# A graph stack on one core: half of the first stage's products as high and low parts, a quarter of its column sums on GpSimd

## What was changed

The second row tile of every pair is now handled as the passes do it: ScalarE's row sum writes the high part, VectorE subtracts it to get the low part in place, and TensorE takes three fp32r matmuls in the place of one. `x` is split into high and low in three portions early in the stage. GpSimd adds the first tile of every second pair (16 of 64 tiles) to a column sum of its own, VectorE the other 48; VectorE's sum now lies in SBUF, no longer in PSUM. Each sweep has its own four PSUM banks, and the scales and residual rows of a sweep are worked on while the next sweep, or the first chunk of the passes, goes on. The loads of the constants move from ScalarE's queue to GpSimd's, the first pair and `x` are loaded in smaller portions.

```diff
-        junk = scr[:, 0]
+        rs, ys, ns, nz = (tmp_r[:, i] for i in range(4))
+        agg_s = tmp_x[:, 0].rearrange("p t d -> p (t d)")
+        rp = tmp_x[:, 1]
+        xr = tmp_x[:, 2:4]
+        junk = tmp_r.rearrange("p i t d -> p (i t d)")
+        col_s = (scr[:, 0], scr[:, 2])
         out_s = scr[:, 1]
-        col_s = scr[:, 2]
+        col_p = tmp_x.rearrange("p i t d -> p (i t d)")
...
+        def pair_tile(n, t):
+            return ring[:, n % FR, t * OC:(t + 1) * OC]
+        SPLIT = [i for i in range(2 * NO)]
+        def is_split(i, t):
+            return t == 1 and i in SPLIT
+        def split_high_buf(i):
+            b = SPLIT.index(i) % 2
+            return flat(high_ring[:, HIGH - 1]) if b else flat(xs1[:, 1, NT // 2:NT, :])
+        def split_low_buf(i):
+            part = OT * (i % FR) + 1
+            return flat(low_ring[:, part] if part < RAW else high_ring[:, part - RAW])
+        X_PARTS = (slice(0, OT), slice(OT, 4 * OT), slice(4 * OT, 8 * OT), slice(8 * OT, NT))
+        X_SPLIT = {1: slice(0, 4 * OT), 3: slice(4 * OT, 8 * OT), 6: slice(8 * OT, NT)}
+        POOL_PAIRS = [i for i in range(2 * NO) if i % 2]
...
-            first = FR * OT
             rows = x.rearrange("(t p) d -> p t d", p=P)
-            sp.dma_start(x0[:, 0:first, :], rows[:, 0:first, :]).then_inc(x0_in[0], 16)
-            for sweep in range(2):
-                for n in range(NO):
-                    if sweep == 0 and n == 1:
-                        sp.dma_start(x0[:, first:NT, :], rows[:, first:NT, :]).then_inc(x0_in[1], 16)
-                    sp.wait_ge(o_pe, sweep * NO + n + 1)
-                    sp.wait_ge(o_act, sweep * (OT * NO) + OT * (n + 1))
-                    sp.wait_ge(o_dve, sweep * NO + n + 1)
-                    src = adj[n * OT * P:(n + 1) * OT * P, sweep * OC:(sweep + 1) * OC]
-                    sp.dma_start(ring[:, n % FR, :].rearrange("p (t c) -> p t c", t=OT),
-                                 src.rearrange("(t p) c -> p t c", p=P)).then_inc(loaded[n % FR], 16)
-            done = 2 * NO + FR - FR // 2
-            sp.wait_ge(o_pe, done)
-            sp.wait_ge(o_act, OT * done)
-            sp.wait_ge(o_dve, done)
+            def load_x(part):
+                sp.dma_start(x0[:, X_PARTS[part], :], rows[:, X_PARTS[part], :]).then_inc(x0_in[part], 16)
+            load_x(0)
+            for i in range(2 * NO):
+                sweep, n = divmod(i, NO)
+                sp.wait_ge(o_pe, i + 1)
+                sp.wait_ge(o_act, OT * (i + 1))
+                sp.wait_ge(o_dve, i + 1)
+                if i >= FR:
+                    wait_some(sp, o_pool, len([j for j in POOL_PAIRS if j <= i - FR]))
+                src = adj[n * OT * P:(n + 1) * OT * P, sweep * OC:(sweep + 1) * OC]
+                if i == 0:
+                    for t in range(OT):
+                        sp.dma_start(pair_tile(i, t), src[t * P:(t + 1) * P, :]).then_inc(first_in[t], 16)
+                    load_x(1)
+                else:
+                    sp.dma_start(ring[:, i % FR, :].rearrange("p (t c) -> p t c", t=OT),
+                                 src.rearrange("(t p) c -> p t c", p=P)).then_inc(loaded[i % FR], 16)
+                if i in (3, 4):
+                    load_x(i - 1)
...
+            def messages(i):
+                sweep, n = divmod(i, NO)
+                for t in range(OT):
+                    u = n * OT + t
+                    out = [psum[:, 4 * sweep + c, :] for c in range(OC // CH)]
+                    if sweep == 0 and u in [part.start for part in X_PARTS]:
+                        pe.wait_ge(x0_in[[part.start for part in X_PARTS].index(u)], 16)
+                    landed(pe, i, t)
+                    tile = pair_tile(i, t)
+                    if is_split(i, t):
+                        high, low = split_high_buf(i), split_low_buf(i)
+                        if sweep == 0:
+                            pe.wait_ge(x0_low, len([k for k in X_SPLIT if X_SPLIT[k].start <= u]))
+                        pe.wait_ge(o_act, OT * (FR + i) + t + 1)
                         for c in range(OC // CH):
-                            last = nc.tensor.matmul(psum[:, c, :], x0[:, n * OT + t, :],
-                                                    tile[:, t, c * CH:(c + 1) * CH],
-                                                    start=(n + t == 0), stop=(n == NO - 1 and t == OT - 1))
-                    last.then_inc(o_pe, 1)
+                            nc.tensor.matmul(out[c], xs0[:, 0, u, :], high[:, c * CH:(c + 1) * CH], start=False, stop=False)
+                        for c in range(OC // CH):
+                            nc.tensor.matmul(out[c], xs0[:, 1, u, :], high[:, c * CH:(c + 1) * CH], start=False, stop=False)
+                        pe.wait_ge(o_low, SPLIT.index(i) + 1)
+                        for c in range(OC // CH):
+                            last = nc.tensor.matmul(out[c], xs0[:, 0, u, :], low[:, c * CH:(c + 1) * CH],
+                                                    start=False, stop=(u == NT - 1))
+                    else:
+                        for c in range(OC // CH):
+                            last = nc.tensor.matmul(out[c], x0[:, u, :], tile[:, c * CH:(c + 1) * CH],
+                                                    start=(u == 0), stop=(u == NT - 1))
+                last.then_inc(o_pe, 1)
+            def degrees(sweep):
                 pe.wait_ge(ident_ready, 4)
+                pe.wait_ge(o_col, sweep + 1)
+                pe.wait_ge(o_pool, len([j for j in POOL_PAIRS if j < NO * (sweep + 1)]))
+                pe.wait_ge(o_copied, 4 * sweep + 1)
+                for t in range(NT // 2):
+                    nc.tensor.matmul(psum[:, 4 * sweep, t:t + 1], col_s[sweep][:, t * P:(t + 1) * P], ones[:, :],
+                                     start=True, stop=False)
+                    last = nc.tensor.matmul(psum[:, 4 * sweep, t:t + 1], col_p[:, t * P:(t + 1) * P], ones[:, :],
+                                            start=False, stop=True)
+                last.then_inc(o_mm, 1)
+            def out_rows(sweep):
                 pe.wait_ge(consts, 16 * N_CONSTS)
-                pe.wait_ge(o_copied, sweep * 5 + 1)
-                for t in range(NT // 2):
-                    last = nc.tensor.matmul(psum[:, 4, t:t + 1], col_s[:, t * P:(t + 1) * P], ones[:, :],
-                                            start=True, stop=True)
-                last.then_inc(o_mm, 1)
                 pe.wait_ge(o_scale, sweep + 1)
                 for bank in range(4):
-                    pe.wait_ge(o_copied, sweep * 5 + bank + 2)
+                    pe.wait_ge(o_copied, 4 * sweep + bank + 1)
                     for t in range(TPC):
                         cut = slice((bank * TPC + t) * P, (bank * TPC + t + 1) * P)
-                        last = nc.tensor.matmul(psum[:, 4 + bank, t * D:(t + 1) * D], out_s[:, cut], w_out_s[:, :],
-                                                start=True, stop=True)
+                        last = nc.tensor.matmul(psum[:, 4 * sweep + bank, t * D:(t + 1) * D], out_s[:, cut],
+                                                w_out_s[:, :], start=True, stop=True)
                     last.then_inc(o_mm, 1)
+            for i in range(2 * NO):
+                messages(i)
+                if i == NO + 2:
+                    degrees(0)
+                if i == NO + 4:
+                    out_rows(0)
...
@@ -463,6 +537,10 @@
             for T in range(TILES):
                 c, g = divmod(T, NG)
                 multiply(T)
+                if T == 1:
+                    degrees(1)
+                if T == 3:
+                    out_rows(1)
...
+            def split_x(k):
+                part = X_SPLIT[k]
+                ve.wait_ge(x0_high, list(X_SPLIT).index(k) + 1)
+                nc.vector.tensor_tensor(xs0[:, 1, part, :], x0[:, part, :], xs0[:, 0, part, :].bitcast(fp32),
+                                        ALU.subtract).then_inc(x0_low, 1)
+            sums = [Steps(ve, dve_step, sweep * SWEEP_STEPS) for sweep in range(2)]
+            def column_sums(i):
+                sweep, n = divmod(i, NO)
+                steps, col = sums[sweep], col_s[sweep]
+                for t in range(OT):
+                    landed(ve, i, t)
+                    if t == 0 and i in POOL_PAIRS:
+                        pass
+                    elif n * OT + t == 1:
+                        steps.inc(nc.vector.tensor_tensor(col, pair_tile(i, 0), pair_tile(i, 1), ALU.add))
+                    elif n * OT + t > 1:
+                        steps.wait()
+                        steps.inc(nc.vector.tensor_tensor(col, col, pair_tile(i, t), ALU.add))
+                if i in SPLIT:
+                    ve.wait_ge(o_act, OT * (FR + i) + 2)
+                    nc.vector.tensor_tensor(split_low_buf(i), pair_tile(i, 1), split_high_buf(i).bitcast(fp32),
+                                            ALU.subtract).then_inc(o_low, 1)
```

(189 more changed lines are left out.)

## The computation

```python
def _message(X, A, W):
    deg = jnp.sum(A, axis=1, keepdims=True)
    A_norm = A / jnp.where(deg > 0, deg, 1.0)
    return A_norm @ X @ W
X_in = _message(X, A, W_in)
X_out = _message(X, A.T, W_out)
x = _layernorm(x + X_in + X_out)
```

## The kernel as it stood

| what | value |
|---|---|
| median of 3 runs | 2438.14 us |
| profiled execution, its own time | 2437.32 us |
| its span | 2435.5 us |
| first matmul of the stage | at 10.23 us |
| small matmuls between the sweeps | at 124.78 us; second sweep starts at 135.84 us |
| small matmuls after the second sweep | at 245.71 us (3.63 us of column sums, 5.46 us of rows) |
| first matmul of the passes | at 261.78 us |
| VectorE, one tile into the column sum | 2.299 us, 62 records |
| VectorE, low part of a tile in the passes | 2.290 us, 384 records |
| ScalarE, one row sum | 1.911 us, 64 records |

### Profiler output for the unedited kernel

How to read it: one execution, slowest core, us unless ns; L and a number is a source line. 1 busy time by engine, 2 the same in 40 slices (tenths; PEclk the granted TensorE clock), 3 DMA queues, 4 the chain that set the end, 5 groups by cost and what they waited for, 6 DMA issues and landing times. The chain is left out here.

```text
span 2435.5 us, 33350 instructions
## 1 busy us (share of the span) xinstructions
PE 2355.3 (97%) x12704; PEld 1942.0 (80%) x12704; DVE 2056.6 (84%) x2696; ACT 1602.5 (66%) x1976; POOL 326.0 (13%) x320
## 2 busy tenths in 40 slices
PE   8999899999999999999999979999999799999997
PEld 3454788777788888888888859999999689999996
DVE  6676799999988888888889888888888689999995
ACT  5565577766677766677767656666666566666664
POOL 0000001154400000000024320111111201111111
PEclk9999999999999999999999989999999999999999
DMA  9867699999999989999999854444444354544540
GB/s 373 310 253 283 250 357 352 350 352 353 349 391 380 377 331 343 343 360 378 377 349 342 320 190 141 144 147 147 144 145 148 89 175 148 151 152 147 150 137 14
DMA packets 110411, 623.68 MB, mean 256 GB/s; under 512 B 12528, under 2 KB 15344, under 8 KB 52912
## 3 DMA queue, kind: packets, MB, share of 16 engines
q1 hardware_dynamic: 103936, 608.22, 69.3%
q0 software_dynamic: 4224, 12.59, 1.5%
q10 hardware_dynamic: 2096, 0.79, 0.1%
HBM read 613.16 MB, written 8.39 MB: 255 GB/s over the span
## 5 line engine op out<-in xcount | busy, mean ns | idle before, releaser
L579 DVE TENSOR_TENSOR low_ring<-raw_ring,high_ring 128x2048 fp32r<-128x2048 f32 x384 | 874.4, 2290 | 124.1 <-ACT high_ring L1024 119.9
L1024 ACT ACTIVATE high_ring<-raw_ring 128x2048 fp32r<-128x2048 f32 x384 | 735.4, 1916 | 258.6 <-PE psum L423 249.1
L421 PE MATMUL psum<-high_ring,xs 128*128 128x512 f32 x1536 | 608.9, 396 | 19.6 <-DVE low_ring L579 19.6
L422 PE MATMUL psum<-low_ring,xs 128*128 128x512 f32 x1536 | 599.7, 390 | 0.0
L423 PE MATMUL psum<-high_ring,xs 128*128 128x512 f32 x1536 | 599.7, 390 | 0.0
L1139 ACT ACTIVATE pt_h<-psum 128x512 fp32r<-128x512 f32 x512 | 295.4, 597 | 283.4 <-PE psum L511 272.6
L856 DVE TENSOR_TENSOR pt_l<-psum,pt_h 128x512 fp32r<-128x512 f32 x512 | 341.4, 687 | 108.3 <-ACT pt_h L1139 102.1
L499 PE MATMUL psum<-pt_h,xs 128*128 128x256 f32 x2048 | 421.6, 289 | 2.3 <-DVE pt_l L856 2.2
L421 PEld LDWEIGHTS psum<-high_ring,xs 128*128 128x128 f32 x1536 | 289.2, 188 | 88.4 <-DVE low_ring L579 20.7
L499 PEld LDWEIGHTS psum<-pt_h,xs 128*128 128x128 f32 x2048 | 334.2, 190 | 12.4 <-DVE pt_l L856 7.6
L423 PEld LDWEIGHTS psum<-high_ring,xs 128*128 128x128 f32 x1536 | 289.0, 188 | 61.4
(11 more groups left out here) (129 smaller groups left out, 2016.0 us busy)
## 6 DMA issues: line engine op xcount, KB each, us to landing
raw_ring<-in_adj_t_dram SPq DMA_DIRECT2D x384, 1024.0 KB, 5.0
ring<-in_adj_dram SPq DMA_DIRECT2D x256, 512.0 KB, 3.7
ring<-in_adj_dram SPq DMA_DIRECT2D x32, 2048.0 KB, 8.1
x_d<-ys POOLq DMA_DIRECT2D x16, 256.0 KB, 6.2
xr<-x_d POOLq DMA_DIRECT2D x8, 256.0 KB, 7.1
h_d<-hy POOLq DMA_DIRECT2D x16, 128.0 KB, 2.3
x_s<-x_d POOLq DMA_DIRECT2D x16, 128.0 KB, 4.3
out_dram<-hz POOLq DMA_DIRECT2D x16, 128.0 KB, 2.3
```

Source lines behind the costliest of these rows:

```text
L421: nc.tensor.matmul(o, x_high, high[:, j, :], start=(u == 0), stop=False)
L422: nc.tensor.matmul(o, x_high, low[:, j, :], start=False, stop=False)
L579: nc.vector.tensor_tensor(flat(low_tile(T)), raw_tile(T), flat(high_tile(T)).bitcast(fp32), ALU.subtract).then_inc(low_made, 1)
L1024: nc.scalar.activation(flat(high_tile(T)), raw_tile(T), ACT.Copy).then_inc(high_made, 1)
```

## Measured

Run time went up by 1.4%.

The kernel with the change takes 2473.37 us (median of 4 runs, 2468.01 to 2477.13) against 2437.98 us before (4 runs): a ratio of 1.0144, 95% interval 1.0128 to 1.0160, or 35 us slower. The profiled execution is the longest of the four: 2477.13 us, with a span of 2475.3 us.

What follows compares the result with a forecast made beforehand. VectorE was to bound the first stage: 179 + 4 + 73 = 256 us, ending at 266, passes starting at 270. Costs of 8 us there and 13 us in the passes, 21 us together, gave 2459 us, range 2408 to 2510.

Steps and rivals of the forecast that it cites:

- The direction: Whole kernel: slower by over 0.2%, given a chance of 0.60; the forecast time was 2459 us.
- the rival: First stage: GpSimd's additions slip in without holding VectorE, TensorE bounds it, 2410 us; faster by over 0.2% had chance 0.33.
- 4.6 us a hold: First stage: one GpSimd addition of 2048 elements holds VectorE up for about 4 x 1.14 = 4.6 us.
- The sum: VectorE's first-stage work: 179 us additions and subtractions, 4 us splitting x, 73 us holds; 256 us, from 10 to 266 us.
- 16 holds, 73 us: First stage: GpSimd's 16 additions, each holding VectorE up about 4.6 us, cost it 73 us.
- The start of the passes: After the first stage: VectorE ends at 266 us, passes start at 270 us in place of 261.8, costing 8 us.
- 11 us pause between the sweeps: First stage, between its sweeps: this pause mostly disappears from TensorE's path.
- the sum had 4: End of first stage: high and low parts of the first tile bring the passes from 266 to 270 us.
- The forecast added 13 us: In the passes: second sweep's small matmuls, with the doubled column part, now lie there and cost some 13 us.
- 217 us of TensorE work: Rival's first stage: TensorE's 223 - 27 + 13 + 8 = 217 us, passes starting near 221 us.
- 27 us off TensorE: First stage: replacing 128 of 256 matmuls by three fp32r matmuls each relieves TensorE of 27 us.

## Looking back

### Why the prediction was right

- **The direction and its cause held.** The kernel became slower, 2473 us against 2459 us forecast, because VectorE became the limit of the first stage (busy 59.69 of 60 us in the kernel after) and GpSimd's additions lengthened its work. The range, 2408 to 2510 us, was wide enough to hold the rival's time as well; what speaks for the mechanism are the runs. Main cause: a GpSimd addition, which reads SBUF, and a VectorE instruction with two SBUF operands exclude one another here. VectorE instructions that were held by an addition took 6.63 us in place of 2.28. With the additions cut to one column, all else unchanged, the kernel took 2433.3 us, 40 us less; with GpSimd filling its sum with zeros in place of adding, so that it reads nothing, 2433.6 us.
- **How it was read from the profile before.** A GpSimd addition of 512 elements had taken 7.25 us while VectorE was subtracting, and another had ended 1.14 us after the subtractions did. Four times 1.14 us gave 4.6 us a hold, the time for which one addition of 2048 elements stops VectorE; the trace after shows 4.35 us, and 4.54 us for the shortest addition. The Trainium skill, GPSIMD Engine Reference, Elementwise — side-by-side cycle accounting, gives 4497 ns for this addition; the trace agrees, with 4544 ns for the shortest.
- **The Trainium skill, SBUF — State Buffer, Who interferes with whom**, says that a VectorE instruction with two SBUF inputs contends with a GpSimd instruction that reads SBUF, and not with one that only writes it. Both halves showed here: 6.63 us beside an addition, 4.68 us for two instructions beside a fill.
- **The number of holds was slightly too high.** The sum took 16 holds, 73 us. Two of the 16 are plain copies of 1.9 us and one addition fell beside residual rows, which have an operand in PSUM. The groups of the trace after are longer than 2.29 us an instruction by 41 us over 44 additions, 9 us over 16 subtractions and 9 us over 8 others: 59 us.
- **The start of the passes was mis-sized, and errors partly cancelled.** The forecast had VectorE's part of the stage end at 266 us and the passes start at 270; the trace after has 270.4 and 279.45 us. The holds came out 14 us shorter. Against that, the sum left out about 7 us of VectorE's scales and residual rows, and 11.9 us that VectorE stood idle between the sweeps. It had taken the 11 us pause between the sweeps as gone; but the degree matmuls (the small matmuls that finish the column sums) of the first sweep still stand between two of VectorE's tasks, and took 10.2 us. And 9.1 us passed between VectorE's end and the first product, where the sum had 4: TensorE's last products, then 4.48 us for the first low part.
- **The first chunk was mis-sized.** The first chunk is the part of the six passes behind the first stage that runs from their first product to its rows on TensorE, 27.4 us before; the change moves the small matmuls of the second sweep into it. The forecast added 13 us, it took 20.8 us more. The durations of the small matmuls were taken from the kernel before, where the degree matmuls of the second sweep lasted 3.63 us. Twice as many lasted 10.6 us, since TensorE's clock fell to half under them (from 1.00 to 0.50 of full speed) and stayed there for the first 6 us of the products that followed. With VectorE adding all tiles, and so half as many of them, they took 3.7 us and the chunk 38.4 us.
- **The rival** was that GpSimd's additions slip in between and the stage is TensorE's, 2410 us. Even without them the kernel took 2433 us: with VectorE adding all, 16 us were won at the start of the passes (245.86 us in place of 261.78) and 11 us lost in the first chunk. With fills in place of the additions, the passes started at 238.7 us, not at the 221 us of the rival's sum. Its 217 us of TensorE work are near the 218 us that TensorE was busy there from 8 us on; the sum seems to lack the 8 to 10 us before the first matmul, and it lacks most of the 12 us of TensorE's waits.
- **What the split was worth.** By the rates of the trace before (0.842 us for a plain matmul, 0.633 us for three of its parts) it takes 27 us off TensorE, but it puts 32 subtractions on VectorE. With VectorE adding all tiles, the kernel with the split takes 2433.5 us, VectorE being busy 48.8 of 50 us; without it 2433.9 us, TensorE being busy 50 of 50 us. The limit moved and the time did not.

### What to carry to other kernels

Before giving GpSimd a share of VectorE's work, look at where the operands of both lie: if VectorE reads two operands from SBUF and GpSimd reads SBUF, the share can cost VectorE nearly the GpSimd instruction's whole length, here 4.35 us to save 2.28. Whether GpSimd would have helped with VectorE's sum left in PSUM, as in the kernel before, was not run; a sign that it might is that the residual rows, with one operand in PSUM, took 4.21 to 4.68 us beside an addition in three runs and 4.22 us without one. A busy share of nearly 100% with fewer instructions completed than their lengths allow is a sign: compare the mean duration of one group with the same group elsewhere. And work moved behind a boundary is hidden only if the engine that does it has time to spare there; TensorE had none in the passes (busy 400 of 400 us), and with the small matmuls put back ahead of them the kernel took the same time, 2473.7 us.

### What the runs showed that had not been expected

- GpSimd got its turn each time after at most one VectorE instruction in this stage: seven of its 14 records last 6.1 to 6.7 us, which I read as a wait of 1.5 to 2.2 us and 4.5 us of work. In the passes of the kernel before, an addition at 518.73 us had waited about 6 us, through four of VectorE's instructions in a row, for 1.1 us of work, though one at 465.00 us took only 2.51 us in all. What decides when VectorE lets it in was not tried.
- Two SBUF operands are not the only case of a hold: the VectorE instructions that took 2.09 us in place of 1.11 beside the addition at 465.00 us, in the trace before, subtract and scale one tile, with the other operands one number a row. No run here separates the kinds.
- TensorE's clock fell while it did nothing but degree matmuls of one column, without a pause: pairs of records 0.22 us apart at first, 0.43 us at the end. The second sweep of the kernel before, with 3.63 us for half as many, gave no hint of it, but its first did: there they took 3.98 us, the granted clock was 0.79 from 126.7 to 128.8 us, and the rows behind them ran at 0.60.
